# The first of four normalisations taken on rows of tokens, with VectorE's mean and variance instructions and transposes on TensorE

### Which function is being tuned?

```python
h  = layernorm(x, ln1_g, ln1_b)                # the normalisation that the change is about
hp = shift(h)                                  # the token before
xr = mu_r * h + (1 - mu_r) * hp                # and xk, xv with mu_k, mu_v
r, k, v = sigmoid(xr @ Wr.T), xk @ Wk.T, xv @ Wv.T
ek = exp(u + k)
x  = x + (r * (ek * v / (ek + 1e-8))) @ Wout.T
# second normalisation and mix; sigmoid(xr2 @ Wcr.T) * (relu(xk2 @ Wck.T)**2 @ Wcv.T) is added to x
# x = layernorm(x0 + x); ternary weights from mean(abs(weight)); x = layernorm(x + x @ w.T + bias)
```

### Which lines change?

x comes a second way, as rows of tokens (xr). A block is three tiles of 128 tokens by 2048 channels, at 0, 128 and 215, which overlap. For each tile VectorE runs four bn_stats of 512 columns and one bn_aggr; ScalarE takes Ln and Exp of the variance; two tiles are normalised in place by ScalarE, one by VectorE. TensorE transposes the 16 chunks (three float32 transposes each, into PSUM), ScalarE brings each out with gain and bias, GpSimd subtracts the shifted columns (dif), and VectorE mixes three times from dif and aT. The first two slices of r, k, v run chunk by chunk in six banks as the mixes come. The head is 36 units (slices 0 to 3, all three blocks), with twelve weight slices held, and nothing is loaded twice. The matmuls with ones, the channelwise scale and shift, and the ScalarE half of each mix are gone from the first normalisation.

```diff
-HEAD = 5
-EARLY = 9
+HEAD = 4
+EARLY = 12
+ROWS = (0, 128, 215)
+FIRST = 6
+LAG = (0, 0, 0, 0, 1, 3)
...
-    order = [(w, s, b) for b in range(2) for w in "rkv" for s in range(3)]
-    order += [(w, s, b) for s in (3, 4) for w in "rkv" for b in range(2)]
-    order += [(w, s, 2) for w in "rkv" for s in (2, 3, 4)]
+    order = [(w, s, b) for b in range(3) for s in range(HEAD) for w in "rkv"]
     for s in range(HEAD, LAST):
         order += [(w, s, b) for w in "rkv" for b in range(3)]
-        if s < HEAD + 2:
-            order += [(w, s - HEAD, 2) for w in "rkv"]
...
+        # sync_prog
+        for t in range(3):
+            for h in range(2):
+                e.dma_start(out=row(0, t)[:, 1024 * h:1024 * h + 1024],
+                            in_=xr[ROWS[t]:ROWS[t] + 128, 1024 * h:1024 * h + 1024]).then_inc(s_xr0[t][h], 16)
+        for b in (1, 2):
+            if b == 1:
+                e.wait_ge(s_w[SLOT[3]], 16)
+            else:
+                e.wait_ge(s_lift, 16)
+                e.wait_ge(s_w[SLOT[8]], 16)
...
-        e.wait_ge(s_mm, U[("v", 4, 2)] + 1)
+        e.wait_ge(s_mm, U[("v", HEAD - 1, 2)] + 1)
...
+        # pool_prog
+        e.wait_ge(s_xr0[1][1], 16)
+        for i in range(FIRST):
+            load(i)
+        for b in range(3):
+            lo = lo_of("r", b)
+            for c in range(CH):
+                i = CH * b + c
+                e.wait_ge(s_y1, i + 1)
+                if b == 0:
+                    e.tensor_scalar(aT[:, i % 4, 2:3], aT[:, i % 4, 2:3], vec[:, V_MASK, 0:1], None,
+                                    ALU.mult).then_inc(s_mk, 1)
...
+                e.tensor_sub(dif[:, i % 2, lo:W], aT[:, i % 4, lo + 1:343],
+                             aT[:, i % 4, lo:W]).then_inc(s_dif, 1)
+                if b == 0 and c >= 4 and FIRST + c - 4 < EARLY:
+                    load(FIRST + c - 4)
...
+        # tensor_prog
+        def lift(b, c):
+            i = CH * b + c
+            if c == 0:
+                e.wait_ge(s_za, 2 * (b + 1))
+                e.wait_ge(s_zd, b + 1)
+            if i >= 2:
+                e.wait_ge(s_y1, i - 1)
+            for t in range(3):
+                tr = e.transpose(ps[6 + i % 2][:, ROWS[t]:ROWS[t] + 128],
+                                 row(b, t)[:, 128 * c:128 * c + 128], ident[:, :])
+            tr.then_inc(s_lift, 1)
...
-        ln1_stats_folded()
-        ln1_stats(1)
+        lift(0, 0)
+        lift(0, 1)
+        for b in range(3):
+            for step in range(CH + max(LAG)):
+                c = step + (8 if b else 2)
+                if c < CH:
+                    lift(b, c)
+                for (w, s), lag in zip([(w, s) for s in range(2) for w in "rkv"], LAG):
+                    k = step - lag
+                    if k == 0:
+                        unit_begin(w, s, b)
+                    if 0 <= k < CH:
+                        unit_part(w, s, b, [k])
+            for j, (w, s) in enumerate((w, s) for s in range(2, HEAD) for w in "rkv"):
+                unit_begin(w, s, b)
+                for h in range(2):
+                    if b < 2 and j >= 2:
+                        lift(b + 1, 2 * j + h - 4)
+                    unit_part(w, s, b, range(8 * h, 8 * h + 8))
...
+        # scalar_prog
+        for b in range(3):
+            for c in range(CH):
+                y1(b, c)
+                if b and c == 3:
+                    evict("r", 3, b - 1)
+                if b and c == 5:
+                    evict("k", 3, b - 1)
+            if b < 2:
+                rsqrt1(b + 1, 0, 3)
+                z1(b + 1, 0)
+            for t in range(2):
+                for w in "rk":
+                    evict(w, t, b)
+            if b < 2:
+                z1(b + 1, 1)
+            for w in "rk":
+                evict(w, 2, b)
...
+        # vector_prog
+        def bn1(b, t):
...
+                for q in (2 * h, 2 * h + 1):
+                    e.bn_stats(out=bnst[:, t, q, :], in_=row(b, t)[:, 512 * q:512 * q + 512]).then_inc(s_bs, 1)
+            e.wait_ge(s_bs, 4 * i + 4)
+            e.bn_aggr(out=mv[:, b, t, :], in_=bnst[:, t, :, :]).then_inc(s_mv, 1)
...
+        def mix(b, c):
...
+            for w, done in zip("rkv", (s_mixr, s_mixk, s_mixv)):
+                e.scalar_tensor_tensor(M[:, MPOS[w], b, c, lo:W], dif[:, i % 2, lo:W],
+                                       vec[:, V_MU + "rkv".index(w), c:c + 1], aT[:, i % 4, lo:W],
+                                       ALU.mult, ALU.add).then_inc(done, 1)
...
+        for b in range(3):
+            for c in range(CH):
+                mix(b, c)
+                if b < 2 and c in ((11, 12, 13) if b == 0 else (9, 10, 11)):
+                    bn1(b + 1, c - (9 if b else 11))
...
+            if b < 2:
+                nmr1(b + 1, 0, 3)
+                z1(b + 1)
+            evict_v(0, b)
+            evict_v(1, b)
```

More of the change, by code:

```diff
@@ L79, in load_key @@
 def load_key(w, s, b):
-    if w in ("r", "k", "v") and s < 2 and b == 2:
-        return w, s, 2
     return (w, s // 2) if w == "f8" else (w, s)
@@ L91, in load_plan @@
         last_unit[key] = i
-    rkv = [7, 8, 9, 10, 11, 12, 13, 16, 17, 7, 10, 13, 8, 11, 16]
-    rkv += [(9, 7, 8, 12, 10, 11, 13)[i % 7] for i in range(39)]
-    freed = rkv[47:54]
+    rkv = [7, 8, 9, 10, 11, 12, 13, 16, 17, 18, 19, 20] + [7 + i % 7 for i in range(36)]
+    freed = rkv[41:48]
     by_o = freed[:4] + list(range(7)) + freed[4:] + [14, 15]
@@ L107, in load_plan @@
         else:
-            slots.append(after_ck[i - 86])
+            slots.append(after_ck[i - 80])
     count, use, prev = {}, [], []
@@ L165, in build_program @@
     M = at("M", [128, 3, 3, CH, XP], BF16, 33024)
-    za = at("za", [128, CH, XP], F32, 10816)
-    zb = [at(f"zb{j}", [128, 8, XP], F32, 33024 + 11008 * (3 * j + 2)) for j in range(2)]
+    rows = [[at(f"rows{b}_{t}", [128, D], F32,
+                33024 + 11008 * (3 * t + 2) if b == 1 else 8224 + 8192 * t) for t in range(3)]
+            for b in range(2)]
     X = at("X", [128, 3, 17, XP], F32, 33024)
@@ L183, in build_program @@
     w_t = at("w_t", [128, 2, 1024], FP8, XIN + 9216)
+    dif = at("dif", [128, 2, 344], F32, XIN + 8192)
     o_ = XIN + 11264
@@ L188, in build_program @@
     sqt = at("sqt", [128, 2, 2, 344], F32, o_)
-    ffst2 = at("ffst2", [128, 2, 1024], F32, o_); o_ += 5504
+    ffst2 = at("ffst2", [128, 2, 1024], F32, o_)
+    wsl += [at(f"wsl{18 + j}", [128, CH, 128], BF16, o_ + 4096 * j) for j in range(3)]
+    o_ += 5504
     S_at = [(o_, o_ + 2752), (aT_at, aT_at + 2752)]
@@ L195, in build_program @@
     ones = at("ones", [128, 128], F32, o_); o_ += 512
+    ident = at("ident", [128, 128], F32, o_); o_ += 512
     vec = at("vec", [128, 12, CH], F32, o_); o_ += 768
@@ L202, in build_program @@
     S_at.append((o_, o_ + 2752))
-    c1 = {}
     c2 = {}
     for n in ("mug", "ng", "mub", "nb"):
-        c1[n] = at("c1" + n, [128, 3, CH], F32, o_); o_ += 192
         c2[n] = at("c2" + n, [128, 2, CH], F32, o_); o_ += 128
-    zs1 = at("zs1", [128, CH, 2], F32, o_); o_ += 128
+    bnst = at("bnst", [128, 3, 4, 6], F32, o_); o_ += 288
+    mv = at("mv", [128, 3, 3, 2], F32, o_); o_ += 96
+    nmr = at("nmr", [128, 3, 3], F32, o_); o_ += 64
+    rstd = at("rstd", [128, 3, 3], F32, o_); o_ += 64
     gx1 = at("gx1", [128, CH], F32, o_); o_ += 64
@@ L221, in build_program @@
     s_vec, s_ones, s_con = sem("s_vec"), sem("s_ones"), sem("s_con")
-    s_x = [[sem(f"s_x{n}{g}") for g in range(8)] for n in range(3)]
-    s_w = [sem(f"s_w{i}") for i in range(18)]
+    s_xr0 = [[sem(f"s_xr0{t}{h}") for h in range(2)] for t in range(3)]
+    s_xr = [None] + [[sem(f"s_xr{b}{t}") for t in range(3)] for b in (1, 2)]
+    s_w = [sem(f"s_w{i}") for i in range(21)]
     s_mm, s_ea, s_ed = sem("s_mm"), sem("s_ea"), sem("s_ed")
-    s_sq1, s_st1, s_st = sem("s_sq1"), sem("s_st1"), sem("s_st")
+    s_st = sem("s_st")
     s_msq, s_var, s_rs, s_ab = sem("s_msq"), sem("s_var"), sem("s_rs"), sem("s_ab")
@@ L228, in build_program @@
     s_y, s_z = sem("s_y"), sem("s_z")
-    s_a1, s_l1, s_fix1, s_zs1 = sem("s_a1"), sem("s_l1"), sem("s_fix1"), sem("s_zs1")
-    s_v1, s_h1 = sem("s_v1"), sem("s_h1")
+    s_id, s_bs, s_mv = sem("s_id"), sem("s_bs"), sem("s_mv")
+    s_ln1, s_rs1 = sem("s_ln1"), sem("s_rs1")
+    s_nmr, s_za, s_zd = sem("s_nmr"), sem("s_za"), sem("s_zd")
+    s_lift, s_y1, s_mk, s_dif = sem("s_lift"), sem("s_y1"), sem("s_mk"), sem("s_dif")
+    s_mixr, s_mixk, s_mixv = sem("s_mixr"), sem("s_mixk"), sem("s_mixv")
+    s_v1 = sem("s_v1")
     s_ff = [sem(f"s_ff{i}") for i in range(4)]
@@ L264, in tern_landed, with row, wait_mixed @@
         return 16 * (8 + FF1 // 4 + (t - FF1) // 2 + 1)
[L266 to L269, removed]
+    def row(b, t):
+        return rows[b % 2][t][:, :]
+    def wait_mixed(e, i):
+        e.wait_ge(s_mixv, i + 1)
     def r_gate(s, b):
@@ L296, in wait_sum @@
     def wait_sum(e, n):
[L297 to L300, removed]
+        e.wait_ge(s_st, 2 * (n - 3) + 1)
```

(251 more changed lines are left out.)

31 lines of the change are left out of this document (10 added, 21 removed).

### What does the profiler show before the change?

The page is one execution under the profiler, slowest core; times in us unless marked ns, Lnnn a source line. Parts: engine busy times, 40 slices in busy tenths (PEclk is TensorE's granted clock), DMA queues, the critical chain, the costliest instruction groups (busy, mean ns, idle before and its releaser), DMA issues.

```text
span 1071.9 us, 19076 instructions; the slowest of 8 cores (1061.1 to 1072.1 us)
## 1 busy us (share of the span) xinstructions
PE 977.7 (91%) x6342; PEld 643.0 (60%) x6342; DVE 608.6 (57%) x903; ACT 401.1 (37%) x737; POOL 143.9 (13%) x230
## 2 busy tenths in 40 slices
PE   5969899979999899999998899999999997799990
PEld 3546566646666566656665566666666664566660
DVE  5888893110115421356898867133555648777897
ACT  4787682424431111012325564311111123565331
POOL 2100001100000002000134634201111200000000
PEclk9989899989999899999999899999999998899995
DMA  9931519999997748993798028998998912200123
GB/s 218 173 86 41 83 28 175 220 211 231 228 203 170 169 93 187 167 288 116 176 192 163 1 75 176 235 233 175 228 194 207 183 32 64 75 1 27 80 86 126
DMA packets 44302, 155.86 MB, mean 145 GB/s; under 512 B 4912, under 2 KB 9136, under 8 KB 44208
## 3 DMA queue, kind: packets, MB, share of 16 engines
q0 software_dynamic: 19872, 74.52, 40.7%
q1 hardware_dynamic: 19152, 54.76, 17.1%
q10 hardware_dynamic: 5184, 25.36, 6.6%
HBM read 195.40 MB, written 21.10 MB: 202 GB/s over the span
## 4 chain that ended last, share of the span: by engine, by line
PE 59%; DMA 15%; DVE 10%; issue 9%; ACT 5%; SPq 1%; DVEq 1%; ACTq 0%; POOL 0%; POOLq 0%
PE ps L563 56%; DMA ffst<-wt_ffn 8%; DMA wsl<-wt_o 3%; DMA zb<-xB 3%; ACT aT L631 2%; DVE x4b L867 1%; DVE X L867 1%; DVE S L928 1%; DMA wts<-w_t 1%; DVE S L925 1%; DVE x4a L867 1%; ACT Xh L720 1%; SPq L327 1%; PE ps L502 1%; PE ps L507 1%
## 5 line engine op out<-in xcount | busy, mean ns | idle before, releaser
L563 PE MATMUL ps<-M,wsl 128*128 128x342 bf16 (+1 forms) x2304 | 347.2, 313 | 27.1 <-POOL M L439 9.4
L563 PEld LDWEIGHTS ps<-M,wsl 128*128 128x128 bf16 x2304 | 228.0, 99 | 146.2 <-issue 33.3
L563 PE MATMUL ps<-mb,wsl 128*128 128x342 bf16 (+2 forms) x1536 | 227.5, 310 | 7.4 <-DVE mb L981 5.0
L563 PE MATMUL ps<-Xh,wsl 128*128 128x342 bf16 (+1 forms) x1536 | 223.6, 308 | 0.0
L563 PEld LDWEIGHTS ps<-mb,wsl 128*128 128x128 bf16 x1536 | 149.9, 98 | 85.1 <-issue 9.3
L563 PEld LDWEIGHTS ps<-Xh,wsl 128*128 128x128 bf16 x1536 | 149.7, 97 | 74.2 <-issue 0.8
L896 DVE TENSOR_TENSOR tmp<-ps,gates 128x342 f32<-128x342 f32 (+1 forms) x48 | 24.6, 512 | 192.7 <-PE ps L563 98.0
L563 PE MATMUL ps<-Xh,w 128*128 128x342 bf16 (+1 forms) x768 | 112.9, 310 | 0.0
L563 PEld LDWEIGHTS ps<-Xh,w 128*128 128x128 fp8e4 x768 | 75.6, 98 | 37.6 <-issue 1.0
L991 DVE TENSOR_TENSOR tmp<-ps,r_t 128x342 f32<-128x342 f32 (+1 forms) x48 | 24.5, 511 | 113.4 <-PE ps L563 113.4
L665 ACT ACTIVATE r_t<-ps 128x342 f32<-128x342 f32 (+1 forms) x48 | 21.9, 456 | 150.0 <-PE ps L563 143.5
(11 more groups left out here) (109 smaller groups left out, 862.3 us busy)
## 6 DMA issues: line engine op xcount, KB each, us to landing
ffst<-wt_ffn SPq DMA_DIRECT2D x64, 512.0 KB, 11.3
wsl<-wt_r POOLq DMA_DIRECT2D x18, 512.0 KB, 10.8
wsl<-wt_k POOLq DMA_DIRECT2D x18, 512.0 KB, 11.5
wsl<-wt_v POOLq DMA_DIRECT2D x18, 512.0 KB, 11.2
X<-xB ACTq DMA_DIRECT2D x12, 688.0 KB, 11.3
x1s<-X ACTq DMA_DIRECT2D x12, 688.0 KB, 10.1
wsl<-wt_o POOLq DMA_DIRECT2D x16, 512.0 KB, 20.5
wsl<-wt_ck POOLq DMA_DIRECT2D x16, 512.0 KB, 17.2
```

Of the source, the lines that this page charges most:

```text
L563: mm = e.matmul(bank(key)[:, lo:W], lhs[:, k, :], rhs, start=(k == 0), stop=(k == CH - 1))
```

### How fast was the old version?

| what | value |
|---|---|
| time before, median of 3 runs | 1075.02 us (1074.51 to 1075.51) |
| the profiled execution's own time | 1073.62 us |
| span of the slowest core on the page | 1071.9 us |
| PE busy | 977.7 us (91%) |
| VectorE (DVE) busy | 608.6 us (57%) |
| ScalarE (ACT) busy | 401.1 us (37%) |
| GpSimd (POOL) busy | 143.9 us (13%) |

### Did it help?

Run time went up by 0.69%.

| | before | after |
|---|---|---|
| median of 12 runs | 1075.22 us | 1082.6 us |
| ratio, 95% interval | | 1.0069 (1.0055 to 1.0083) |
| PE busy, of the page's core | 977.7 us | 955.2 us |
| VectorE busy | 608.6 us | 597.6 us |
| ScalarE busy | 401.1 us | 340.3 us |

One of the twelve executions of after ran in the chip's slow state (1136.4 us), and the ratio is of the fast ones. TensorE, VectorE and ScalarE are all busy for less time than before, and the kernel is slower. The places to look are the waits.

The account below looks back on a forecast made before the run. PE's units were taken to bound the kernel: 1075 us, plus 18 us for a later head, minus 9 us of waits given back behind it, made 1084 us, range 1068 to 1097.

Parts of the forecast that it names:

- What takes their place is VectorE's: In the head, VectorE's mixes, statistics, normalising and evictions replace PE's sums and wait for x; about 114 us after the first mix.
- The statistics were put at 9 us a block: VectorE in the head: an estimated 0.65 us for a bn_stats, 9 us a block with the aggregates.
- Mixing was put at 28 us a block: VectorE in the head: three mixes of 0.57 us a chunk, with gaps some 1.75 us, 28 us a block.
- The row tile normalised by VectorE: VectorE in the head: normalising one row tile was claimed to take 2 us.
- Between blocks VectorE waits for a chain, some 7 us beyond its own work: From last mix through ScalarE's tiles and evictions, transpose, lift-out and subtraction: VectorE waits some 7 us, twice.
- The 17 us put behind the last mix: End of the head: six units of block 2 stand behind the end of mixing, 17 us, giving 36 units at 171 us.
- Mixing ends near 154 us: VectorE in the head: first mix near 26 us, about 114 us of work and two chain waits, last mix near 154 us.
- the wait for x: Start of the old head: PE's wait for two blocks of x was claimed to be removed by the change.
- Nine units that the old head had more: End of the head: the old one had 45 units against 36; the nine cost 21.4 us.
- 18 us behind: End of the head: 192 us, with the nine units counted, against 173.8 us before, 18 us behind.
- sums behind unit 9: Old head: the sums on PE behind unit 9, put at about 14 us, were to be removed.
- 9 us given back behind the head, without the six repeated slices: Behind the head: of 11 us of PE waits for evictions, 9 us go without six repeated slices and with less to load.

### Why was the prediction right, and which of its steps were not?

The time (1084 us forecast, 1082.6 measured), the direction and the main reason, that VectorE takes TensorE's place as the limit of the head, came out. But two terms of the sum were wrong by 11 and 14 us and cancelled each other. With only its count of units put right, the same sum gives a head 4 us behind and 1070 us, which is faster than before. So the mechanism was forecast, and the closeness of the time, and even the direction, are in part luck.

**The main cause.** The kernel is slower because VectorE's series work, the statistics and the mixes with what they wait for, sets the pace of the head, from the first mix at 23.8 us to the last at 165.5 us. TensorE finishes its 36 units at 182.4 us. The kernel before had 39 units done at 173.8 us; with 2.3 us a unit (two in 4.64 us, from 75.62 to 80.26 us of after) that is 36 at about 167 us. So TensorE's start at 24.5 in place of 46.5 us ends in a delay of about 15 us. What shows that VectorE's series work is the cause: with bn_stats on 8 of 512 columns in two of the three blocks the kernel took 1072.91 us, 9.7 less; with GpSimd's subtraction cut to 8 columns, so that the mixes ran undisturbed, 1067.65 us, 15 less. With every transpose done twice, 144 more on TensorE, the kernel took 1082.09 us, as much as the changed kernel. Either of the first two costs is larger than the measured loss of 7.4 us. That loss is, to within 2 us, the 15 us less the 9 or so that come back behind the head, as told below. One more thing belongs to the delay. The last mix of the kernel before ended no earlier (166.1 us, and 165.2 after, medians of the cores), but only 9 us passed from it to the end of the head, and 17 after. Before, VectorE mixed a block weight by weight, so that TensorE ran units of r and k while v was mixed; after, it mixes chunk by chunk for all three, and the six units of slices 2 and 3 wait for the last chunk. No run changed that order alone, so what it costs is not shown.

**"What takes their place is VectorE's", as the limit of the head: right.** The statistics were put at 9 us a block and measured 8.25 (three tiles of 2.75 us, bn_stats at 0.68 us each). Mixing was put at 28 us a block; blocks 1 and 2 measured about 28 and 30 us without the other instructions. Its price of 1.75 us for three, 0.58 us each, was taken from mixes of the kernel before, and that it fitted is partly luck: undisturbed the new mix needs 0.49 us from start to start, and beside GpSimd's subtraction 0.63, a slowing that the forecast didn't have.

**The row tile normalised by VectorE was put at 2 us and took 1.35.** The Trainium skill, "VectorE: DVE Perf Modes", section on the perf-mode tier table, has 1227 ns for a float32 tensor_scalar of 2048 elements in SBUF, at twice the plain rate. The trace is near it with 1347 ns, while ScalarE takes 2095 ns for the same tile.

**"Between blocks VectorE waits for a chain, some 7 us beyond its own work": right in size, and one link was another.** From the last mix of block 0 at 71.3 us to the first of block 1 at 82.7 us pass 11.4 us, of which VectorE waits 7.6 (3.04 and 4.58); its own row tile and evictions are the rest. The forecast had ScalarE's second tile ahead of the transposes. That tile was ready at 78.6 us, and the transposes stood behind two whole units on TensorE until 80.3 us. The 17 us put behind the last mix were right (165.5 to 182.4 us).

**"Mixing ends near 154 us": wrong, 165.5 us.** The missing term is a wait in block 0. The first mix came even earlier than forecast (23.8, not 26 us), but then VectorE waited 13.4 us for differences: 5.9, 2.4, 1.2 and 1.0 us while TensorE stood behind the weights of its first six units, and with it the transposes of the next chunks, and then four times 0.72 us because GpSimd did a mask, a subtraction and the issue of a weight load for each chunk, 2.28 us in all. The prediction took the wait for x as removed, and forgot that six weight slices are now needed at once, as soon as the first mixes are there. That these waits belong to the weights and to GpSimd is read from the trace; no run took them away alone.

**Nine units that the old head had more: wrong, there were three.** The description of the kernel before says 45 units for the old head and 99 more of r, k, v, as the prediction does. The order holds 18 + 12 + 9 = 39, since slices 0 and 1 of block 2 were put off, and 105 more. This made the forecast delay 14 us too large, and hid the 11 us that block 0 was too small: 18 us behind was forecast, and 182.4 + 7 - 173.8, some 16 us, is what came (14 us by the medians of the cores, 182.1 and 174.9 us). Another reading was off and entered no term: TensorE's sums behind unit 9 were put at about 14 us, and in the trace of before they take 18.5 us (78.7 to 97.2 us, core 3).

**"9 us given back behind the head, without the six repeated slices": right.** The waits alone give 6.6 us (13.4 before, 6.8 after, median of the cores). Behind a wait TensorE also runs at a lower granted clock for a while (0.83 from 200 to 220 us, after). With that counted it is some 9 us: from the end of the head to TensorE's sum of the absolute sums pass 134.7 us after and 136.5 us before (medians of the cores), and after has three units, 7 us, more to do in them. That the loads are the reason is supported, not settled: with six loads put back behind the head, more densely than before, the kernel took 1101.56 us, and those waits were 17.2 us.

**The waits of 5.2 us for a bank**, in blocks 1 and 2, weren't foreseen, and hardly matter: with the eviction that frees the bank three chunks earlier the kernel took 1081.65 us.

### What carries over to other kernels?

When work moves from one engine to others, add up the series of the engine that is last in line, stage by stage; that the totals of TensorE, VectorE and ScalarE all go down says nothing. An instruction handed to GpSimd isn't off VectorE if it runs beside VectorE instructions that read two SBUF operands: beside the mixes here it cost VectorE as much as doing it itself (1.89 and 1.88 us for a chunk), while beside bn_stats it cost next to nothing. Count the units on either side of a boundary from the order in the code before comparing two boundaries, and when a stage starts earlier, ask whether the loads it needs can be there too.

### What did the runs show of the hardware?

Mixes (two SBUF inputs, 128x342) take 0.49 us each from start to start undisturbed and 0.63 us beside GpSimd's subtraction. The group by line and shape of after, 82 to 102 us, where GpSimd subtracts for half of the time, has the neighbours:

```profile
L439 POOL TENSOR_TENSOR dif<-aT 128x342 f32<-128x342 f32 x11 | 10.0, 910 | 25.4 <-ACT aT L649 15.9 <-DVE M L930 9.5
...
L942 DVE TENSOR_TENSOR mb<-tmp,gates 128x341 bf16<-128x341 f32 x2 | 1.5, 744 | 0.2
L940 DVE TENSOR_TENSOR tmp<-ps,gates 128x341 f32<-128x341 f32 x2 | 1.0, 499 | 0.0
```

The multiplication with both inputs in SBUF goes from 0.52 us (0.515 with the subtraction cut to 8 columns) to 0.74 us, and the one that reads PSUM and SBUF stays at 0.50. The Trainium skill, "SBUF — State Buffer", section "Who interferes with whom", says that a VectorE instruction with two SBUF inputs contends with a GpSimd instruction that reads SBUF, since its second input comes by the shared read interface; these rows agree. It isn't a wait for GpSimd's whole span: three mixes lose 0.4 to 0.5 us beside a subtraction that takes 0.76 us when alone (0.20 us with 8 columns) and 0.95 us beside them.

Six weight loads of 512 KB (as stored) put behind the head cost 19 us, 3.2 us each, where the DMA share is 1.00 (180 to 340 us), ScalarE's absolute sums wait for their DMA with TensorE's evictions behind, and TensorE runs at a granted clock of 0.83 to 0.94 in three of the windows of 20 us that have waits. A bn_stats of 512 float32 columns takes 0.68 us and one of 8 columns 0.15 us.
